# Image and key passes placed one by one between the steps of a text chain, and two maxima over partitions taken by a transpose

### What is the reference?

```python
x = x + tanh(g_xattn[0]) * cross_attention(layernorm(x), ctx)          # 16 heads over 1500 keys
# text chain: ffn of layer 0
X = layernorm(x); nx = rmsnorm(X)
X = X + softmax(scores(nx)) @ v(nx) @ Wo.T                             # 4 heads over 56 tokens
nx = rmsnorm(X)
combine = top2(softmax(nx @ Wr.T + expert_bias))
X = X + shared(nx) + sum_e combine[e] * expert_e(nx)                   # 1 + 8 SwiGLU experts
x = x + tanh(g_ffn[0]) * X
# image chain: layer 1, bitnet_linear = ternary weights, activations in 255 steps of the largest |x| of the tensor
vis   = bitnet_linear(ctx, W_d2v, b_d2v)
image = bitnet_linear(vis, W_img, b_img)                               # "image pass", one per context
kv    = bitnet_linear(image, W_att0 / W_att1, b)                       # "key pass", one per context
# both meet
fused = bitnet_linear(layernorm(x), W_txt, b_txt)                      # then two attentions over kv, mlp, spikes
```

### What does the change do?

The table goes. Every image and key pass is written by hand into each engine's program, and the engines' parts of one pass no longer share a point: TensorE makes image pass 3 behind the scores, ScalarE takes its output behind the exponentials, VectorE takes its maximum in the second rmsnorm. The key passes all lie behind the third expert: six in the expert steps, one in the layer norm, one behind its turn. The maximum over partitions of "img" stays on GpSimd, behind the second rmsnorm's root; those of "vis" and "txt" go over a transpose on TensorE to one row, a VectorE maximum of that row, and a product with a row of ones that spreads the value to all partitions.

```diff
 GpSimd
-            allmax("vis")
...
+            rstd("rms", 2, rms[1]["ss"], rms[1]["rs"], 1e-6)
+            allmax("img")
             ln(2)
-            allmax("txt")
 ScalarE
+            image_out(0)
+            image_out(1)
             act.wait_ge(S("turn"), 2)
             act.activation(turned[:, :], PS[:, 0, :], ACT.Identity, scale=wB("g12")[:, 0:1]).then_inc(S("turned"), 1)
-            beside("q")
             act.wait_ge(S("mqa_q"), 1)
             act.activation(qt[:, :], PS[:, 1, :], ACT.Copy, scale=32 ** -0.5).then_inc(S("qt_ready"), 1)
-            beside("s")
+            image_out(2)
             act.wait_ge(S("mqa_shift"), 1)
             act.activation(mqp, mqp, ACT.Exp).then_inc(S("mqa_exp"), 1)
-            beside("pt")
+            image_out(3)
             act.wait_ge(S("mqa_pt"), 1)
...
+            image_out(4)
+            image_out(5)
...
-            beside("gate")
+            image_out(6)
             act.wait_ge(S("gate_top"), 1)
...
-                beside(i - 1)
+                if i == 0:
+                    image_out(7)
+                if i == 3:
+                    act.wait_ge(S("scaled"), NTH["img"])
...
+                if i >= 4:
+                    keys_out(i - 4)
+            keys_out(5)
+            keys_out(6)
             act.wait_ge(S("turn"), 4)
             act.activation(turned[:, :], PS[:, 0, :], ACT.Copy).then_inc(S("turned"), 1)
+            keys_out(7)
 TensorE
+            def largest_turned(k, bank):
+                pe.wait_ge(S("amax"), NTH[k])
+                pe.transpose(PS[0:1, bank, 0:128], bit[k]["am"], ident).then_inc(S("am_turned_" + k), 1)
+                pe.wait_ge(S("am_largest_" + k), 1)
+                mm(PS[:, bank, 128:129], wB("one", 1), bit[k]["all"][0:1]).then_inc(S("allmax_" + k), 1)
...
+            largest_turned("vis", R2)
             for i in range(4):
                 last = mm(PS[:, 0, 0:448], wB("selL")[:, 128 * i:128 * i + 128], ...)
...
+            image(0)
+            image(1)
+            image(2)
             turn("turn", nat, 0, "nx1_ready")
...
             last.then_inc(S("mqa_s"), 1)
+            image(3)
...
             last.then_inc(S("mqa_pt"), 1)
-            beside("pt")
+            image(4)
...
             last.then_inc(S("mqa_out"), 1)
+            image(5)
...
             last.then_inc(S("logits"), 1)
+            image(6)
...
+                if i == 0:
+                    image(7)
...
+                if i == 3:
+                    pe.wait_ge(S("bkv_ready"), 1)
+                if i >= 3:
+                    keys_pass(i - 3)
+            keys_pass(6)
             turn("turn", nat, 0, "ln_ready", 3)
+            keys_pass(7)
+            largest_turned("txt", 2)
 VectorE
+            def largest_of(k, bank):
+                dve.wait_ge(S("am_turned_" + k), 1)
+                dve.tensor_reduce(bit[k]["all"][0:1], PS[0:1, bank, 0:128], AX.X, ALU.max).then_inc(S("am_largest_" + k), 1)
...
-            rmsnorm(0, A0)
-            beside("q")
+            rmsnorm(0, A0, lambda: image_steps(2))
+            image_largest(0)
+            image_largest(1)
...
+            image_steps(3)
             dve.wait_ge(S("mqa_exp"), 1)
...
-            beside("pt")
+            image_steps(4)
...
-            beside("o")
-            beside("out")
+            image_largest(2)
+            image_steps(5)
             dve.wait_ge(S("mqa_out"), 1)
             link(dve.tensor_tensor(X1[:, :], PS[:, 1, :], A0[:, :], ALU.add))
-            rmsnorm(1, X1)
+            rmsnorm(1, X1, lambda: image_largest(3))
+            image_largest(4)
+            image_steps(6)
...
+            image_steps(7)
             dve.wait_ge(S("gate_e1"), 1)
...
+                if i < 3:
+                    image_largest(5 + i)
+                if i == 2:
+                    dve.wait_ge(S("iam_ready"), B)
+                    dve.tensor_reduce(bit["img"]["am"], iam, AX.X, ALU.max).then_inc(S("amax"), 1)
+                if i == 3:
+                    scales("img", "att")
+                if i >= 3:
+                    keys_steps(i - 3)
...
+            ln(2, x2, nat, lambda: keys_steps(6))
+            keys_steps(7)
```

More of the change, by code:

```diff
@@ L240, in stacked @@
             return S(f"stacked{n % 3}"), 192 * (n // 3 + (1 if n % 3 else 0))
-        IMG = B
-        BESIDE = {"x1": [0], "ln": [1], "rms1": [2], "q": [3], "s": [4], "pt": [5, 6], "o": [7], "out": [8],
-                  "rms2": [9], "logits": [10, 11], "gate": [12], 0: [13], 1: [14], 2: [15], 3: [16], 4: [17]}
         ORDER = [E] + list(range(E))
@@ L330, in allmax @@
                 pool.wait_ge(S("amax"), NTH[k])
-                pool.partition_all_reduce(bit[k]["all"], bit[k]["am"], 128, RMAX).then_inc(S("allmax"), 1)
-                pool.wait_ge(S("allmax"), NTH[k])
+                pool.partition_all_reduce(bit[k]["all"], bit[k]["am"], 128, RMAX).then_inc(S("allmax_" + k), 1)
+                pool.wait_ge(S("allmax_" + k), 1)
             def allsum(k, cols):
@@ L423, in _ @@
             pool.wait_ge(S("tern_rest"), len(TERN) - 1)
-            beside("rms1")
             rstd("rms", 1, rms[0]["ss"], rms[0]["rs"], 1e-6)
@@ L428, in _ @@
             pool.wait_ge(S("fz_zeroed"), 1)
-            for point in ("q", "s", "pt", "o", "out"):
-                beside(point)
             rstd("rms", 2, rms[1]["ss"], rms[1]["rs"], 1e-6)
-            for point in ("rms2", "logits", "gate"):
-                beside(point)
+            allmax("img")
             ln(2)
-            allmax("txt")
             allmax("f1")
@@ L519, in feature @@
                                ACT.Identity, bias=bi, scale=sc, **kw).then_inc(S(name + "_ready"), 1)
[L521 to L539, removed]
@@ L541, in _, with image_out, keys_out @@
-            for point in ("x1", "ln", "rms1"):
-                beside(point)
+            def image_out(n):
+                feature("img", n, bit["vis"]["s"], bias("img"), accum_out=avg[:, n:n + 1])
+            def keys_out(n):
+                for j in range(NC):
+                    act.wait_ge(S("kvn_made"), n * NC + (2 * NC + j + 1))
+                    act.activation(kvn[0:KT, n * NT + 4 * j:n * NT + 4 * j + 4, :],
+                                   PS[0:KT, 3 + (n * NC + j) % 2, :].rearrange("r (t c) -> r t c", t=4), ACT.Copy)\
+                        .then_inc(S("kvn_ready"), 1)
+                feature("kv", n, satt, bkv)
@@ L544, in _ @@
+            act.wait_ge(S("scaled"), NTH["vis"])
+            image_out(0)
+            image_out(1)
             act.wait_ge(S("turn"), 2)
             act.activation(turned[:, :], PS[:, 0, :], ACT.Identity, scale=wB("g12")[:, 0:1]).then_inc(S("turned"), 1)
-            beside("q")
             act.wait_ge(S("mqa_q"), 1)
             act.activation(qt[:, :], PS[:, 1, :], ACT.Copy, scale=32 ** -0.5).then_inc(S("qt_ready"), 1)
-            beside("s")
+            image_out(2)
             act.wait_ge(S("mqa_shift"), 1)
@@ L558, in _ @@
             act.activation(mqo[:, :], PS[:, 0, :], ACT.Copy).then_inc(S("mqa_ot_out"), 1)
-            beside("o")
-            beside("out")
-            beside("rms2")
+            image_out(4)
+            image_out(5)
             act.wait_ge(S("turn"), 3)
             act.activation(turned[:, :], PS[:, 0, :], ACT.Identity, scale=wB("g12")[:, 1:2]).then_inc(S("turned"), 1)
-            beside("logits")
             act.wait_ge(S("gate_shift"), 1)
             act.activation(gt["b"], gt["a"], ACT.Exp).then_inc(S("gate_exp"), 1)
-            beside("gate")
+            image_out(6)
             act.wait_ge(S("gate_top"), 1)
@@ L575, in _ @@
                 act.activation([fus, fb][i % 2][:, :], PS[:, 0, :], ACT.Silu).then_inc(S("silu_ready"), 1)
-                beside(i - 1)
-            beside(E)
+                if i == 0:
+                    image_out(7)
+                if i == 3:
+                    act.wait_ge(S("scaled"), NTH["img"])
+                    act.wait_ge(S("att_sums"), 1)
+                    act.activation(bkv, PS[:, 5, 0:1], ACT.Identity, bias=bias("att"), scale=satt).then_inc(S("bkv_ready"), 1)
+                    act.wait_ge(S("bkv_ready"), 1)
+                if i >= 4:
+                    keys_out(i - 4)
+            keys_out(5)
+            keys_out(6)
             act.wait_ge(S("turn"), 4)
             act.activation(turned[:, :], PS[:, 0, :], ACT.Copy).then_inc(S("turned"), 1)
+            keys_out(7)
             act.wait_ge(S("txt_made"), 1)
@@ L871, in _, with image @@
             last.then_inc(S("attn_out"), 1)
[L874 to L883, removed]
+            def image(n):
+                pe.wait_ge(S("img_quant"), n + 1)
+                pe.wait_ge(S("img_ready"), n + 2)
+                for c in range(NC):
+                    mm(PS[:, 5 + c, 0:CW], T("img", 128), f16view(yq[n % 2], CW * c, CW), stop=False)
+                    last = mm(PS[:, 5 + c, 0:CW], T("img", 128), negoff[:, 0:CW], start=False)
+                last.then_inc(S("img_made"), 1)
```

(66 more changed lines are left out.)

### What does the profiler show before the change?

One profiled execution on the slowest core, in us unless ns is written; L12 is line 12 of the kernel. 1 busy time (PEld: TensorE's weight loads), 2 busy tenths in 40 slices (PEclk: granted clock), 3 DMA queues, 4 the chain that ended last, 5 costly groups with the idle time before them and its releaser, 6 DMA issues.

```text
span 480.4 us, 8805 instructions
## 1 busy us (share of the span) xinstructions
PE 375.7 (78%) x3612; PEld 226.2 (47%) x3612; DVE 314.9 (66%) x608; ACT 219.1 (46%) x303; POOL 52.6 (11%) x60
## 2 busy tenths in 40 slices
PE   2998899999999999988856553789916598885380
PEld 1463556665666575655422332546511265662150
DVE  1697899999997878778695636364542355554427
ACT  1532556565667677779133142677301334432020
POOL 4390010101030211102030001000010000000100
PEclk9997999999999999989958775899975799997775
DMA  6382953141414140000000000000000000000000
GB/s 161 71 205 70 216 139 101 42 121 38 123 42 120 42 121 2 1 2 3 0 0 1 0 1 0 1 1 1 0 0 0 0 1 4 0 3 0 0 0 22
DMA packets 7017, 19.89 MB, mean 41 GB/s; under 512 B 2049, under 2 KB 2177, under 8 KB 6785
## 3 DMA queue, kind: packets, MB, share of 16 engines
q1 hardware_dynamic: 6978, 19.34, 15.9%
HBM read 9.83 MB, written 0.26 MB: 21 GB/s over the span
## 4 chain that ended last, share of the span: by engine, by line
PE 61%; DVE 18%; ACT 10%; issue 5%; DMA 3%; POOL 1%; SPq 1%; ACTq 0%; POOLq 0%; DVEq 0%
PE PS L641 58%; DVE mxp L1171 6%; ACT ctxf L518 3%; DMA ctxf<-in_ctx 2%; PE PS L1044 2%; ACT arena L483 1%; DVE o L1440 1%; DMA qd<-mhl 1%; DVE keep L1187 1%; PE PS L939 1%; PE PS L647 1%; DVE sm L1471 1%; DVE sm L1321 1%; POOL sm L326 1%; ACT yq L595 1%
## 5 line engine op out<-in xcount | busy, mean ns | idle before, releaser
L1171 DVE TENSOR_REDUCE mxp<-PS 112x1 f32<-112x500 f32 x192 | 120.8, 670 | 19.4 <-PE PS L641 18.9
L483 ACT ACTIVATE arena<-PS 125x896 f32<-125x896 f32 x96 | 88.2, 921 | 29.6 <-PE PS L641 29.5
L641 PE MATMUL PS<-arena 125*32 125x112 f32 x1536 | 57.4, 267 | 2.1 <-ACT arena L483 1.0
L641 PEld LDWEIGHTS PS<-arena 125*32 125x32 f32 x1536 | 33.9, 110 | 35.3 <-issue 19.7
L641 PE MATMUL PS<-arena,qd 96*112 96x500 f16 x144 | 47.2, 391 | 3.6 <-DVE mxp L1171 3.0
L641 PE MATMUL PS<-qd,arena 98*125 98x224 f16 x288 | 41.5, 267 | 2.2 <-DMA qd<-mhl 2.2
L641 PE MATMUL PS<-turned,wb 128*128 128x512 f32 (+1 forms) x80 | 32.5, 531 | 9.2 <-ACT tmp L619 3.3
L641 PE MATMUL PS<-yq,tq 128*128 128x500 f16 (+1 forms) x72 | 31.8, 441 | 9.8 <-ACT ctxf L518 6.4
L641 PEld LDWEIGHTS PS<-qd,arena 98*125 98x125 f16 x288 | 31.0, 138 | 9.3 <-issue 4.0
L518 ACT ACTIVATE ctxf<-PS,wa,sm 128x1500 f32<-128x1500 f32 x8 | 12.8, 1601 | 40.2 <-PE PS L641 40.2
L641 PE MATMUL PS<-ctxf,wa 97*128 97x500 f32 x48 | 29.5, 713 | 1.7 <-DMA ctxf<-in_ctx 1.5
(11 more groups left out here) (216 smaller groups left out, 594.6 us busy)
## 6 DMA issues: line engine op xcount, KB each, us to landing
wb<-in_b SPq DMA_DIRECT2D x6, 722.0 KB, 4.5
arena<-k SPq DMA_DIRECT2D x36, 93.8 KB, 2.2
arena<-keep SPq DMA_DIRECT2D x36, 93.8 KB, 2.2
ctxf<-in_ctx SPq DMA_DIRECT2D x4, 562.5 KB, 7.0
ctxf<-in_ctx SPq DMA_DIRECT2D x2, 1125.0 KB, 10.3
spare<-k SPq DMA_DIRECT2D x12, 93.8 KB, 2.1
spare<-keep SPq DMA_DIRECT2D x12, 93.8 KB, 2.2
wa<-in_a SPq DMA_DIRECT2D x1, 326.0 KB, 3.0
```

Of the source, the lines that this page charges most:

```text
L483: act.activation(pt[k % 3][0:KT, :].rearrange("r (k n) -> r k n", k=2), PS[0:KT, STB + 2 * (k % 2):STB + 2 * (k % 2) + 2, 0:448], ACT.Exp, ...
L641: return pe.matmul(out, lhsT, rhs, start=start, stop=stop, **kw)
L1171: dve.tensor_reduce(mxp[:, n % 2, i:i + 1], PS[0:BR, R0 + i % 2, 0:CW], AX.X, ALU.max)\
```

### What were the times without the change?

| stretch, us | what the text chain does there | PE busy, us | granted clock |
|---|---|---|---|
| 232 to 250 | output of the cross attention, layer norm, first rmsnorm | 13.26 of 18 | 0.76 |
| 250 to 270 | queries, keys, scores, softmax of the text's attention | 11.26 of 20 | 0.76 |
| 270 to 288 | weighted values and output of that attention | 10.80 of 18 | 0.75 |
| 288 to 301 | second rmsnorm | 4.70 of 13 | 0.61 |
| 301 to 317 | logits, gate | 10.87 of 16 | 0.89 |
| 317 to 339 | experts with a key pass each | 21.97 of 22 | 1.00 |
| 339 to 350 | experts alone | 9.77 of 11 | 1.00 |
| 350 to 363 | layer norm, largest magnitude of the text | 1.82 of 13 | 0.65 |

### What happened to the run time?

Change in run time: -6.7%.

The changed kernel takes 450.94 us (median of 4 runs, 445.79 to 452.71), the kernel before 480.59 us beside it: a ratio of 0.9332, 95% interval 0.9218 to 0.9446. The ratios here leave out runs over 1.5% above the fastest of their kernel, as the one at 452.71 us, which the medians keep. The profiled execution took 449.95 us, its span is 448.2 us, the mean granted TensorE clock 0.924 against 0.890. The forecast was 459.5 us, 452 to 468: the direction was right, the gain was larger than the range allowed, by 1.1 us, which is less than the spread of the four runs.

What follows compares the result with a forecast made beforehand. Waits, not products, were taken to bound the stretch from first to last attention (TensorE busy about 91 of 139 us). Terms summed to about 22.5 us off 480.6; with some lost to a lower clock, 459.5 us, 452 to 468.

Steps and rivals of the forecast that it cites:

- a lower clock: Whole kernel: some of the summed saving would be lost to a lower TensorE clock, 1.4 us.
- the text's output that lay waiting for VectorE: Text output made at 283.5 us, added at 289.61 behind the last image maximum: 6.0 us saved.
- the two image passes ahead of the weights' copies: After the text weights' transposes: 8.0 us falls to 2.5 with one image pass not waited for, 5.5 saved.
- the query copy: Copy of the text's queries, which waits for an image output: about 3 us saved.
- the gate: Logits to first expert product, 14.7 us with key passes between, own steps about 6.8: 8 us saved.
- the norm: Second norm: GpSimd's 5.48 us between a maximum over partitions and the norm goes, 5.5 us saved.
- lost in the expert steps: Six instead of four expert steps carry a key pass, 4.9 instead of 3.0 us; image scale stalls the fourth: 5 lost.
- the last key passes: Behind the experts: the two last key passes push the norm and its turn, 1.5 us lost.
- The way to the other side: Expert steps: key passes run at half clock, waiting on scale and ScalarE's copies; over 15 us back, about 474.
- the first sums: First sums: the turn of the maximum over TensorE delays them by 1.2 us.
- the text's maximum: GpSimd's 2.44 us before the text maximum goes; turn and last key pass give about 2 back: 0.4 saved.

### Why the forecast had the right cause and too small a gain

The forecast was 459.5 us (452 to 468), from a sum of 22.5 us saved (its terms add to 22.7), less 1.4 us for a lower clock; measured were 450.94 us against 480.59.

**The main cause is order.** Each engine works through its program in order, and the passes for the image side stood ahead of short steps that the next engine of the text chain was waiting for. Moving the passes, with nothing else changed (the placement table rewritten, every engine still doing its part of a pass at the same point), brought 463.23 us, about half of the gain (ratio 0.9654 against 0.9332). The other half came with the engines' parts placed apart. Of that, tying VectorE's maxima to the roundings again took the changed kernel from 450.94 to 456.13 us. Placing only ScalarE's outputs later, on top of the moved table, gave 461.94 us, no more than the spread. No run changed TensorE's placement alone, so how the second half divides among engines stays open. Part of it is also that six key passes lie in the expert steps instead of the eight that the rewritten table has there: 39.0 against 42.2 us for the experts in the two traces, of which some 1 us comes back in the key passes behind them.

**The terms read from one wait each were right.** The forecast took 6.0 us for the text's output that lay waiting for VectorE, measured 6.0 (the addition starts 0.04 us behind the output instead of 6.1); 5.5 for the two image passes ahead of the weights' copies, measured 6.6 (8.0 to 1.4 us); 3 for the query copy, measured 3.1 (from the start of the queries' products to the scores 8.4 to 3.5 us, of which 1.8 are the shorter products); 8 for the gate, measured 8.2 (14.7 to 6.5 us); 5.5 for the norm, measured 5.4 from the addition to the scaling (9.3 to 3.9); 5 lost in the expert steps, measured 4.4; 1.5 lost by the last key passes, measured 1.1. The way to the other side, expert steps with a key pass at half clock, did not come: they took 4.9 us as before, at a granted clock of 1.00.

**The step that failed is the clock.** The forecast kept TensorE's products at their old lengths and took something off for a lower clock. The granted clock rose instead: over the span it was 0.916 to 0.935 in the four runs of the changed kernel and 0.882 to 0.910 in the 33 runs of the kernel before that were taken beside the experiments, and in the profiled executions TensorE was busy for 367.6 us instead of 375.7. In these two traces the products of the text's queries and keys took 1.98 us instead of 3.78, the transposes 2.96 instead of 3.62, the weighted values and the output 2.26 instead of 4.00, the first two groups of scores of layer 1 8.33 instead of 10.54: 6.4 us, none of it in the sum. Against it stand 1.7 us on the first sums, which ran slower behind the turn's wait, and 1.1 on the second turn and the logits. Net that is 3.6 us, and with the 1.4 that the forecast had taken off, about 5 of the 8.6 it was short. Most of the rest is in terms that came out better by 0.4 to 1.1 us each: the weights' copies, the text's maximum, the expert steps and the last key passes. These are sums over one trace of each kernel, which lie 32.4 us apart where the medians lie 29.65 apart.

The sign of this step is well borne out, its size only roughly, since the length of such a group also differs between executions of one program: up to the queries' products the kernel with the moved table and the one with ScalarE's outputs later as well are the same, yet these products took 1.98 us in one and 3.78 in the other. With both maxima back on GpSimd the scores took 10.54 us again and the first sums 6.28, and the same reckoning comes to 3.1 us. Steadier are the weighted values and the output, 2.26 us in the four traces where they follow the transposes within 5.4 us and 3.9 to 4.0 in the four where it takes 7.7 or more. That a filled wait can keep the clock up is supported by products that nobody reads, put into two waits of TensorE in the kernel before: the first group of scores behind them took 2.73 us instead of 5.27, and the two groups 6.87 instead of 10.54, though the whole time (477.54 against 479.21 us) moved by less than its interval shows.

A hardware block that sets TensorE's clock by how busy the engine has been recently is what the Trainium skill describes in "TensorE: Matmul & The Clock Gate", section "What's actually happening". The trace with the filled waits agrees, by 2.73 against 5.27 us for the same 12 products; why two executions of the same program differed, as above, no run here shows.

**The turn over TensorE brought nothing that can be measured, and cost more where it was forecast to cost.** In the changed kernel two of the maxima over the partitions go by a transpose on TensorE, a VectorE maximum and a product. 1.2 us were put down for this ahead of the first sums; it measured 1.1 us of waiting and 1.7 of slower products behind. With both maxima back on GpSimd the kernel took 452.69 us, the same within the spread. The forecast counted 0.4 us for the text's maximum with the last key pass; that stretch measured 1.2.

**The GpSimd wait was not a cost of its own in the kernel before.** The forecast booked 5.5 us for GpSimd's idle time between a maximum over partitions and the second norm, and that much went in the changed kernel. But with the image maximum over TensorE and nothing else changed, so that this wait was gone, the kernel took 478.72 against 479.21 us. Counted from the norm's statistics, the turn behind the norm began after 6.6 us instead of 7.9, since TensorE had a key pass ahead of it, and the logits after 9.2 instead of 9.3, since ScalarE had the output of a key pass ahead of its copy of the turn. In the changed kernel those passes are moved as well, and there the 5.5 us went.

Of the wait itself the Trainium skill says, in "GPSIMD Engine Reference", section "Instruction dispatch", that the first call to a freshly loaded kernel pays about 6 us for loading, with no instruction in the profile. The trace fits that in both directions: 7.3 us idle from the end of the maximum over partitions to the next plain instruction, and 6.1 from a plain one to the next such maximum; no run here shows the loading itself.

### What carries over to other kernels?

When two chains share engines, place each engine's part of the side work on its own, behind the step that another engine is waiting for and no larger than the wait it fills; look for rows where an engine was idle for long, then took a large side step and then a small one that releases the next engine. A gap in the chain of waits is worth its length only if nothing else stands ready to end the stretch a moment later: read what the other engines have queued up to the same step before booking it. And when waits on TensorE shorten or lengthen, price the products behind them at either clock and not at the lengths of the old trace.

### What did the runs show of the hardware?

- The same 12 products of 128x500 in fp32 took between 2.73 us (granted clock 1.00) and 5.27 us (0.50) in these traces. In the kernel before, the two groups behind its waits took 5.27 us each, and the next, at 384.33 us, 2.74. Two executions of the same program had the same four products of 128x512 at 1.98 and at 3.78 us. Single times of the changed kernel spread by 1.5% (445.79 to 452.71 us); the fastest had the highest granted clock (0.935), and the others 0.916 to 0.924.
- A maximum over the partitions by a transpose, a VectorE maximum of the one row and a product with ones took 1.20 us from the end of VectorE's own maximum (228.57) to the first instruction that reads it (229.77, in the changed kernel); on GpSimd, with nothing to wait for, 0.55 us (228.02 to 228.57, in the kernel with the maxima back).
